# A four-stage graph network kernel: the order of ScalarE's side work, one read on another engine, and three start slots

## The chip, the cores and the metric

The kernel runs on one core of one Trainium2 chip. The metric is the device time of one execution in microseconds; the profiled execution also has a span, from its first to its last instruction, and every row of the trace is counted from the start of that span.

## The reference, cut to what matters

64 graphs of 128 nodes with 128 features each go through four stages, each a residual on a layer norm with relu. In short form:

```python
h = relu(layernorm(x)); x = x + gated_gnn(h, adj)     # five layers, below
h = relu(layernorm(x)); x = x + elu(gate * hom(h, adj) + (1 - gate) * h @ W_h)
h = relu(layernorm(x)); x = x + skeleton_gcn(h, adj)  # five groups of the first 25 nodes
h = relu(layernorm(x)); x = x + relu(norm(adj + I) @ (h @ W.T + b))

def gated_gnn(h, adj):
    for l in range(5):
        agg = einsum("bij,bid->bjd", adj != 0, h @ weight[l])
        i_r, i_z, i_n = split(agg @ w_ih.T + b_ih)
        h_r, h_z, h_n = split(h @ w_hh.T + b_hh)
        r, z = sigmoid(i_r + h_r), sigmoid(i_z + h_z)
        h = (1 - z) * tanh(i_n + r * h_n) + z * h
    return h

def skeleton_gcn(x, adj):            # for each group g of node indices
    A = adj[g][:, g] + I; An = dinv * A * dinv
    h = relu(An @ (x[g] @ W1[g]) + b1[g])
    out[g] += softmax(fusion_w)[g] * relu(An @ (h @ W2[g]) + b2[g])
```

All of it is float32; the gate products of the first stage are split into a high and a low fp32r half, three products each.

## The kernel before

**Rounds, steps, slots.** The graphs go in four rounds (r) of 16. A round has 20 steps: five layers times four quads of four graphs. Step n of the 80 does one quad's gated layer on all engines, and beside it two slots of other work, the even slot 2n and the odd slot 2n + 1. `due(slot, lead, at, pace, units)` (L223) returns the work that falls into a slot: the constants at L24 to L33 are start slots inside a round, pace 2 puts the four quads two slots apart, lead 1 means one round (40 slots) later. The second to fourth stage of round r so run beside the gated layers of round r + 1, and those of the last round in a tail behind step 79. The order of work on each engine is written out by hand; engines meet through semaphores.

**A step on TensorE** (L659): the H product `state_product(H_BANK)`, the R and the Z product of the state, the transposes of the next quad's state (`turn_h`, L390), the even slot, the three products of the message (R, Z, I), the next quad's aggregation (L399), the odd slot. The R product waits for `rh_ready` of the step before (VectorE, L1353). The transposes and products of the second and third stage that use the H bank (`turn_out` L456, `turn_zone` L518, `l2_conv2` L566, `turn_back` L578) wait until ScalarE has evicted H (`hb_ready`, L901).

**A step on ScalarE** (L899): evict H (L901), the odd slot of the step before, the copy of the turned state (L872), the even slot, the high half of the state (L876), tanh of R, tanh of Z, copy of the aggregate (L880), tanh of I (L915), and then a part of the odd slot ahead of the next eviction: the linear reads of the second stage and the norms (`ahead_of_eviction`, L891). In the odd slots the rest comes behind the eviction: exp (L760, L764), support and hidden reads (L792, L798, L805), packing (L783), norms of the next round's input (L704), adjacency reads (L718), normT reads (L724).

**A step on VectorE** (L1365): the even slot, then `rh` (L1353), the sum for tanh of I (L1356), the low half of the aggregate (L1346), `zh`, `hd` and the new state `h` (L1329, L1337, L1342), then the odd slot.

**The third stage.** Nine tiles of packed graphs (L26: `SUPPORT`) go through TensorE, a tile at a time: support (L531), read by ScalarE (L792), hidden product (L542) one slot later, read by ScalarE (L798), second support (L555) another slot later, read by ScalarE (`read_support2`, L805), second convolution (L566) in the next even slot but one or sooner (L27: `CONV2`). The second support is made in slots 11, 13, 14, 15, 17, 18, 19, 20 and 21, the second convolution runs in 12, 14, 16 (two tiles), 18, 20 (two) and 22 (two).

**Degrees and bias rows.** VectorE sums the degrees of the skeleton groups (`group_degrees`, L1072) in slot 18 of each round, GpSimd takes their power (L951), and VectorE builds the normalised blocks in slots 22 and 24 (`group_blocks`, L1096). `make_bias_rows` (L1112) runs once, in slot 9 of the first round.

Of the kernel before, what the change touches and what calls it, by code (L numbers as in the profile page):

```python
# [24 lines left out]
STATS2, NORM2, TURN2, PACK_EARLY, PACK_LATE = 6, 7, 8, 11, 15  # L25
# [5 lines left out]
TURN_ADJ, DEGREES_ABS, DEGREES, GROUP_DEGREES, GROUP_BLOCKS, TURN_BLOCKS = 22, 12, 17, 18, 22, (27, 29)  # L31
DEGREE_NORMS, ADD_IDENTITY, MASK_ROUND, LAST_NORMS, BIAS_ROWS = 26, 31, 34, 38, 9
# [3 lines left out]
def graph_stack(nc, x, adj, nodemask, conv_w, w_ih, w_hh, b_ih, b_hh, theta, W_h, W_t, b_t,  # L36
# [26 lines left out]
    with ctx:  # L63
# [633 lines left out]
        def _(act):  # L697
# [104 lines left out]
            def read_support2(r, k):  # L802
                n = TILES[k][3]
                act.wait_ge(sem["l2_sup2"], r * NT + k + 1)
                nc.scalar.activation(sup2[0:n, k % 2, :], C_BANK[0:n, 0:128], ACT.Copy).then_inc(sem["l2_sup2_read"], 1)  # L805

# [22 lines left out]
            def beside(slot):  # L829
# [5 lines left out]
                for r, q in due(slot, 1, TURN1):  # L835
                    l1_read_turned(r, q)
                for r, k, _ in second_conv(slot)[-1:]:
                    act.wait_ge(sem["l2_conv2"], r * NT + k + 1)
# [4 lines left out]
                for r, k in tile_at(slot, 2):  # L843
                    read_support2(r, k)
# [8 lines left out]
                if slot % 2 == 0:  # L853
                    norms_beside(slot)
# [4 lines left out]
                for half in range(2):  # L859
                    for r, q in due(slot, -1, NORM0 + half):  # L860
# [21 lines left out]
            def norms_beside(slot):  # L882
                for r, q in due(slot, 1, NORM2):
                    zone_norm(r, q)
                for half in range(2):
                    for r, q in due(slot, 1, NORM1 + half):
                        norm_relu(1, r, q, x_res, xn, range(2 * half, 2 * half + 2))
                    for r, q in due(slot, 1, NORM3 + half):
                        norm_relu(3, r, q, x_res, xn, range(2 * half, 2 * half + 2))

            def ahead_of_eviction(slot):  # L891

                for r, q in due(slot, 1, LINEAR1):
                    l1_read_linear(r, q)
                norms_beside(slot)

            turned_h(0)
            aggregate_hi(0)
            for n in range(ALL):  # L899
                act.wait_ge(sem["gates_h"], n + 1)  # L900
                nc.scalar.activation(rh[:], H_BANK[:], ACT.Identity, bias=bhh[:, 2:3]).then_inc(sem["hb_ready"], 1)  # L901
                beside(2 * n - 1)
# [13 lines left out]
                ahead_of_eviction(2 * n + 1)  # L916
            for n in range(ALL, ALL + TAIL_STEPS):
                beside(2 * n - 1)
                beside(2 * n)
                ahead_of_eviction(2 * n + 1)  # L920
            beside(2 * (ALL + TAIL_STEPS) - 1)
# [312 lines left out]

# [153 lines left out]
```

## Time and profile before

| | |
|---|---|
| median of 3 runs | 735.29 us (734.84 to 735.64) |
| profiled execution | 734.84 us, span 733.0 us |
| mean granted TensorE clock | 0.994 |

The page of the profile gives the busy time of each engine and, in 40 equal slices of the span, its busy share in tenths. PE is TensorE's matmul, PEld its weight load, DVE VectorE, ACT ScalarE, POOL GpSimd. The ends of matmuls are modelled, so a busy PE is not PE at its peak. In the list of waits a line reads: who waited, for whom, total us, times, longest. In the timeline a line reads: start in us, duration in us, engine, source line, operation, output and inputs, count; in square brackets the idle time of the engine just before it and what ended it.

### The profile page before, as it was taken

To read this page: it belongs to the slowest core of one execution; us is meant where nothing else is said; L and a number is where in the kernel's file an instruction comes from. 1 tells how busy PE (TensorE), PEld (TensorE's weight loads), DVE (VectorE), ACT (ScalarE), POOL (GpSimd) and SP (SyncE) were. 2 spreads that over 40 slices of the span, in tenths; PEclk is the share of its full clock that TensorE was granted. 3 is DMA by queue.
4 is the path that set the end of the run, shared out by engine and by line. 5 is a ranking of instruction groups with operands and counts; after the bars stand their busy time and mean duration, and the time that the engine had idled before them with its cause. 6 is when DMAs were issued, how large, how long until landed. Compare 5 with 4: busy or idle time off the path is not lost.

```text
span 733.0 us, 12659 instructions
## 1 busy us (share of the span) xinstructions
PE 684.8 (93%) x4226; PEld 587.3 (80%) x4226; DVE 564.6 (77%) x1362; ACT 541.5 (74%) x1167; POOL 300.4 (41%) x427
## 2 busy tenths in 40 slices
PE   3999899989999989989999999989999998989986
PEld 2787788879888779878978868879878887978766
DVE  4689986888978886789988886798886786787334
ACT  5577788668788878667878978657888768647653
POOL 4322435464335443573244534573334225642412
PEclk9999999999999999999999999999999999999999
DMA  6520011200000020410000020110000000110001
GB/s 162 126 80 1 2 30 32 58 1 4 6 4 1 1 61 2 130 44 2 5 7 1 2 61 1 59 59 2 6 6 1 1 1 1 58 58 5 9 1 58
DMA packets 47624, 21.10 MB, mean 29 GB/s; under 512 B 9032, under 2 KB 47560, under 8 KB 47560
## 3 DMA queue, kind: packets, MB, share of 16 engines
q1 hardware_dynamic: 47560, 20.29, 10.3%
q8 instruction: 35, 0.57, 0.3%
q14 instruction: 29, 0.24, 0.1%
HBM read 15.27 MB, written 4.19 MB: 27 GB/s over the span
## 4 chain that ended last, share of the span: by engine, by line
PE 55%; DVE 19%; ACT 14%; issue 6%; POOL 4%; DMA 1%; DVEq 0%; SPq 0%; POOLq 0%; ACTq 0%
PE bank L404 9%; PE bank L406 9%; PE bank L405 9%; PE bank L399 6%; DVE rh L1353 3%; PE bank L390 3%; ACT x_in L704 2%; ACT xn L704 2%; DVE bank L1356 2%; PE bank L592 2%; PE bank L604 2%; PE bank L607 2%; POOL rstd L945 2%; ACT rh L901 2%; PE bank L555 2%
## 5 line engine op out<-in xcount | busy, mean ns | idle before, releaser
L961 POOL TENSOR_TENSOR h_lo<-h,h_hi 128x512 fp32r<-128x512 f32 x64 | 82.6, 1291 | 243.2 <-ACT h_hi L876 243.2
L1353 DVE SCALAR_TENSOR_TENSOR rh<-bank,rh 128x512 f32<-128x512 f32 x80 | 55.0, 688 | 87.0 <-ACT bank L909 86.9
L404 PE MATMUL bank<-h_hi,whh_hi 128*128 128x512 f32 x240 | 105.8, 441 | 12.9 <-DVE rh L1353 11.9
L404 PE MATMUL bank<-g_hi,wc_hi 128*128 128x512 f32 x240 | 102.6, 427 | 0.0
L406 PE MATMUL bank<-h_lo,whh_hi 128*128 128x512 f32 x240 | 95.0, 396 | 0.0
L405 PE MATMUL bank<-h_hi,whh_lo 128*128 128x512 f32 x240 | 94.5, 394 | 0.0
L406 PE MATMUL bank<-g_lo,wc_hi 128*128 128x512 f32 x240 | 94.4, 393 | 0.0
L405 PE MATMUL bank<-g_hi,wc_lo 128*128 128x512 f32 x240 | 93.7, 391 | 0.0
L399 PEld LDWEIGHTS bank<-edge,hn 128*128 128x128 f32 x640 | 83.6, 191 | 8.4 <-DVE edge L1061 2.0
L915 ACT ACTIVATE bank<-bank,bih 128x512 f32<-128x512 f32 x80 | 52.9, 661 | 45.2 <-DVE bank L1356 45.1
L399 PE MATMUL bank<-edge,hn 128*128 128x128 f32 x640 | 84.3, 274 | 1.6 <-DVE edge L1061 1.6
L704 ACT ACTIVATE xn<-x_res,shift,rstd 128x128 f32<-128x128 f32 x128 | 55.6, 487 | 34.0 <-POOL shift L947 34.0
L942 POOL TENSOR_TENSOR var_eps<-mv,eps_ln 128x4 f32<-128x4 f32 (+1 forms) x64 | 18.9, 295 | 141.2 <-DVE mv L1053 127.8
L404 PEld LDWEIGHTS bank<-h_hi,whh_hi 128*128 128x128 f32 x240 | 45.4, 189 | 29.6 <-DVE rh L1353 21.9
L880 ACT ACTIVATE g_hi<-bank 128x512 fp32r<-128x512 f32 x80 | 47.9, 599 | 28.4 <-PE bank L399 28.1
L872 ACT ACTIVATE hn<-bank 128x512 f32<-128x512 f32 x80 | 47.6, 596 | 22.6 <-PE bank L390 22.5
L1346 DVE TENSOR_TENSOR g_lo<-bank,g_hi 128x512 fp32r<-128x512 f32 x80 | 54.8, 685 | 11.5 <-ACT g_hi L880 11.3
L945 POOL TENSOR_TENSOR rstd<-var_eps,neg_half 128x4 f32<-128x4 f32 (+1 forms) x64 | 60.6, 947 | 5.0
L901 ACT ACTIVATE rh<-bank,bhh 128x512 f32<-128x512 f32 x80 | 54.7, 684 | 8.8 <-PE bank L406 8.6
L1342 DVE SCALAR_TENSOR_TENSOR h<-zh,hd 128x512 f32<-128x512 f32 x80 | 57.1, 714 | 2.8
L1356 DVE SCALAR_TENSOR_TENSOR bank<-rh,bank 128x512 f32<-128x512 f32 x80 | 55.7, 696 | 2.7
L911 ACT ACTIVATE gz<-bank,brz 128x512 f32<-128x512 f32 x80 | 55.1, 688 | 0.3
(168 smaller groups left out, 1668.1 us busy)
## 6 DMA issues: line engine op xcount, KB each, us to landing
x_in<-in_x SPq DMA_DIRECT2D x8, 512.0 KB, 5.4
adj_in<-in_adj SPq DMA_DIRECT2D x8, 512.0 KB, 5.0
x_res<-in_x SPq DMA_DIRECT2D x16, 256.0 KB, 2.8
out_x<-x_res SPq DMA_DIRECT2D x16, 256.0 KB, 2.3
xz<-x_res SPq DMA_DIRECT2D x16, 50.0 KB
w_sb<-in_L_gnn_W SPq DMA_DIRECT2D x1, 640.0 KB, 5.2
w_sb<-in_L_gnn_W SPq DMA_DIRECT2D x5, 128.0 KB, 5.1
rows<-in_adj SPq DMA_DIRECT2D x32, 0.6 KB
```

What stands on the lines that cost most here:

```text
L399: last = nc.tensor.matmul(TG[:, j * 128:(j + 1) * 128], hn[:, j, :], edge[:, q * QUAD + j, :], start=True, stop=True)
L404: nc.tensor.matmul(dst[:], w_hi, m_hi, start=start, stop=False)
L405: nc.tensor.matmul(dst[:], w_lo, m_hi, start=False, stop=False)
L406: return nc.tensor.matmul(dst[:], w_hi, m_lo, start=False, stop=stop)
L704: last = nc.scalar.activation(dst[:, b, :], src[:, b, :], ACT.Relu, bias=shift[i][:, b:b + 1], scale=rstd[i][:, b:b + 1])
L901: nc.scalar.activation(rh[:], H_BANK[:], ACT.Identity, bias=bhh[:, 2:3]).then_inc(sem["hb_ready"], 1)
L911: nc.scalar.activation(gz[n % 2][:], Z_BANK[:], ACT.Tanh, bias=brz[:, 1:2], scale=0.5).then_inc(sem["z_ready"], 1)
L945: nc.gpsimd.tensor_tensor(rstd[i][0:p, c], var_eps[i][0:p, c], neg_half[0:p, c], ALU.pow).then_inc(sem[f"ln{L}_pow"], 1)
L961: nc.gpsimd.tensor_tensor(h_lo[q][:], h[q][:], h_hi[q][:].bitcast(f32), ALU.subtract).then_inc(sem["h_lo_new"], 1)
L1342: nc.vector.scalar_tensor_tensor(h[q][:], zh[:], 0.5, hd[:], ALU.mult, ALU.subtract).then_inc(sem["h_new"], 1)
L1353: nc.vector.scalar_tensor_tensor(rh[:], R_BANK[:], 1.0, rh[:], ALU.add, ALU.mult).then_inc(sem["rh_ready"], 1)
L1356: nc.vector.scalar_tensor_tensor(I_BANK[:], rh[:], 0.5, I_BANK[:], ALU.mult, ALU.add).then_inc(sem["pre_ready"], 1)
```

## The change

ScalarE: `ahead_of_eviction` and `norms_beside` go; the whole odd slot (`beside(2 * n + 1)`) runs right behind tanh of I, ahead of the next eviction of H. Inside a slot the linear reads of the second stage stand behind its turned reads, and the norms stand where `norms_beside` was called. `read_support2` leaves ScalarE and becomes a `tensor_copy` in VectorE's slot, behind `l1_gate` and ahead of the group additions. The group degrees start in slot 20 instead of 18, the bias rows are made in slot 20 instead of 9 (the constant is 24, the test is `BIAS_ROWS - 4`), and the two halves of the blocks are built in slots 22 and 23 instead of 22 and 24.

```diff
--- before.py
+++ after.py
@@ -28,8 +28,8 @@
 BACK, AGGR3, NORM3, AGGREGATE3, LINEAR3, SCALE3, FINISH3 = 24, 25, 26, 28, 29, 30, 31
 SCALE_LAST = 12
 
-TURN_ADJ, DEGREES_ABS, DEGREES, GROUP_DEGREES, GROUP_BLOCKS, TURN_BLOCKS = 22, 12, 17, 18, 22, (27, 29)
-DEGREE_NORMS, ADD_IDENTITY, MASK_ROUND, LAST_NORMS, BIAS_ROWS = 26, 31, 34, 38, 9
+TURN_ADJ, DEGREES_ABS, DEGREES, GROUP_DEGREES, GROUP_BLOCKS, TURN_BLOCKS = 22, 12, 17, 20, 22, (27, 29)
+DEGREE_NORMS, ADD_IDENTITY, MASK_ROUND, LAST_NORMS, BIAS_ROWS = 26, 31, 34, 38, 24
 STATS0, AGGR0, NORM0, TURN0, EDGES, SPLIT = 13, 14, 16, 26, 33, 35
 
 
@@ -799,11 +799,6 @@
                                                 bias=b1_sb[:, g, e:e + 1])
                 last.then_inc(sem["l2_hid_read"], 1)
 
-            def read_support2(r, k):
-                n = TILES[k][3]
-                act.wait_ge(sem["l2_sup2"], r * NT + k + 1)
-                nc.scalar.activation(sup2[0:n, k % 2, :], C_BANK[0:n, 0:128], ACT.Copy).then_inc(sem["l2_sup2_read"], 1)
-
             def read_group(r, k, at):
 
                 g, b0, G, n = TILES[k]
@@ -834,14 +829,14 @@
                     nc.scalar.activation(fexp[:], fw[:], ACT.Exp, bias=fmax[:]).then_inc(sem["fexp_done"], 1)
                 for r, q in due(slot, 1, TURN1):
                     l1_read_turned(r, q)
+                for r, q in due(slot, 1, LINEAR1):
+                    l1_read_linear(r, q)
                 for r, k, _ in second_conv(slot)[-1:]:
                     act.wait_ge(sem["l2_conv2"], r * NT + k + 1)
                 for r, q in due(slot, 1, TURN2):
                     read_zone(r, q)
                 for r, k, at in second_conv(slot):
                     read_group(r, k, at)
-                for r, k in tile_at(slot, 2):
-                    read_support2(r, k)
                 for r, k in tile_at(slot, 1):
                     read_hidden(r, k)
                 for r, k in tile_at(slot, 0):
@@ -850,13 +845,17 @@
                     read_last_sum(r, q)
                 for r, q in due(slot, 1, EXP1):
                     l1_exp(r, q)
-                if slot % 2 == 0:
-                    norms_beside(slot)
+                for r, q in due(slot, 1, NORM2):
+                    zone_norm(r, q)
                 for r, _ in due(slot, 1, PACK_EARLY, units=1):
                     pack_groups(r, SMALL[:1])
                 for r, _ in due(slot, 1, PACK_LATE, units=1):
                     pack_groups(r, SMALL[1:])
                 for half in range(2):
+                    for r, q in due(slot, 1, NORM1 + half):
+                        norm_relu(1, r, q, x_res, xn, range(2 * half, 2 * half + 2))
+                    for r, q in due(slot, 1, NORM3 + half):
+                        norm_relu(3, r, q, x_res, xn, range(2 * half, 2 * half + 2))
                     for r, q in due(slot, -1, NORM0 + half):
                         norm_relu(0, r, q, x_in, x_in, range(2 * half, 2 * half + 2))
                 for r, q in due(slot, 0, TURN_ADJ, pace=1):
@@ -879,27 +878,11 @@
                 act.wait_ge(sem["g_made"], n + 1)
                 nc.scalar.activation(g_hi[:], TG[:], ACT.Copy).then_inc(sem["g_hi_ready"], 1)
 
-            def norms_beside(slot):
-                for r, q in due(slot, 1, NORM2):
-                    zone_norm(r, q)
-                for half in range(2):
-                    for r, q in due(slot, 1, NORM1 + half):
-                        norm_relu(1, r, q, x_res, xn, range(2 * half, 2 * half + 2))
-                    for r, q in due(slot, 1, NORM3 + half):
-                        norm_relu(3, r, q, x_res, xn, range(2 * half, 2 * half + 2))
-
-            def ahead_of_eviction(slot):
-
-                for r, q in due(slot, 1, LINEAR1):
-                    l1_read_linear(r, q)
-                norms_beside(slot)
-
             turned_h(0)
             aggregate_hi(0)
             for n in range(ALL):
                 act.wait_ge(sem["gates_h"], n + 1)
                 nc.scalar.activation(rh[:], H_BANK[:], ACT.Identity, bias=bhh[:, 2:3]).then_inc(sem["hb_ready"], 1)
-                beside(2 * n - 1)
                 if n + 1 < ALL:
                     turned_h(n + 1)
                 beside(2 * n)
@@ -913,12 +896,10 @@
                     aggregate_hi(n + 1)
                 act.wait_ge(sem["pre_ready"], n + 1)
                 nc.scalar.activation(I_BANK[:], I_BANK[:], ACT.Tanh, bias=bih[:, 2:3]).then_inc(sem["n_ready"], 1)
-                ahead_of_eviction(2 * n + 1)
+                beside(2 * n + 1)
             for n in range(ALL, ALL + TAIL_STEPS):
-                beside(2 * n - 1)
                 beside(2 * n)
-                ahead_of_eviction(2 * n + 1)
-            beside(2 * (ALL + TAIL_STEPS) - 1)
+                beside(2 * n + 1)
 
 
         @block.gpsimd
@@ -1232,6 +1213,11 @@
                 pause(dve, "dve_passed")
                 nc.vector.bn_aggr(mv[2][0:PACKED, q, :], stats[2][0:PACKED, q, :]).then_inc(sem["ln2_mv"], 1)
 
+            def read_support2(r, k):
+                n = TILES[k][3]
+                dve.wait_ge(sem["l2_sup2"], r * NT + k + 1)
+                nc.vector.tensor_copy(sup2[0:n, k % 2, :], C_BANK[0:n, 0:128]).then_inc(sem["l2_sup2_read"], 1)
+
             def add_group(r, k):
                 g, b0, G, n = TILES[k]
                 if g == 0:
@@ -1293,6 +1279,8 @@
                     l1_finish(r, q)
                 for r, q in due(slot, 1, GATE1):
                     l1_gate(r, q)
+                for r, k in tile_at(slot, 2):
+                    read_support2(r, k)
                 for r, k, _ in second_conv(slot):
                     add_group(r, k)
                 for r, q in due(slot, 1, SCALE3):
@@ -1313,11 +1301,11 @@
                     degrees_abs(r, q)
                 for r, q in due(slot, 0, DEGREES):
                     degrees(r, q)
-                if slot == BIAS_ROWS:
+                if slot == BIAS_ROWS - 4:
                     make_bias_rows()
                 for r, _ in due(slot, 0, GROUP_DEGREES, units=1):
                     group_degrees(r)
-                for r, half in due(slot, 0, GROUP_BLOCKS, pace=2, units=2):
+                for r, half in due(slot, 0, GROUP_BLOCKS, pace=1, units=2):
                     if half == 0:
                         group_norms(r)
                     group_blocks(r, half)
```

## Rows read from the trace of the kernel before

**Rows 1.** The page: busy time by engine, and the granted clock in 40 slices.

```profile
PE 684.8 (93%) x4226; PEld 587.3 (80%) x4226; DVE 564.6 (77%) x1362; ACT 541.5 (74%) x1167; POOL 300.4 (41%) x427
...
PEclk9999999999999999999999999999999999999999
```

**Rows 2.** Windows: start:end, length, busy us and count by engine, clock, DMA share, GB/s.

```profile
158.86:328.10 169.24, 163.35 (x1031) 141.33 (x1031) 139.44 (x331) 132.68 (x292) 75.06 (x105) 1.00 0.10 27
```

**Rows 3.** The list of waits, whole span.

```profile
DVE rh L1353 <- ACT bank L909: 86.9, 56, 3.3
...
PE bank L404 <- DVE rh L1353: 11.9, 12, 2.3
...
ACT rh L901 <- PE bank L406: 8.6, 13, 1.3
...
PE bank L578 <- ACT rh L901: 2.1, 3, 0.7
...
PE bank L518 <- ACT rh L901: 1.2, 3, 0.4
```

**Rows 4.** Timelines of ScalarE and TensorE, slots 8 and 10 of the second round.

```profile
194.06 0.63 ACT L764 ACTIVATE ex<-neg 128x512 f32<-128x512 f32 x1
...
194.44 0.25 PE L518 MATMUL bank<-ident,xz 100*128 100x100 f32 x1
...
200.94 0.68 ACT L901 ACTIVATE rh<-bank,bhh 128x512 f32<-128x512 f32 x1
...
202.44 0.63 ACT L764 ACTIVATE ex<-neg 128x512 f32<-128x512 f32 x1
...
201.76 0.28 PE L518 MATMUL bank<-ident,xz 100*128 100x100 f32 x1 [0.39 <-ACT rh L901]
```

**Rows 5.** Groups of instructions (two), then timelines of VectorE and TensorE, slots 16 to 22.

```profile
L805 ACT ACTIVATE sup<-bank 100x128 f32<-100x128 f32 x16 | 4.3, 269 | 1.3 <-PE bank L555 1.3
...
L1145 DVE COPY w3T<-bank 128x128 f32<-128x128 f32 x1 | 0.3, 278 | 0.0
...
224.48 0.69 DVE L1342 SCALAR_TENSOR_TENSOR h<-zh,hd 128x512 f32<-128x512 f32 x1
...
224.31 0.59 PE L566 MATMUL bank<-normT,sup 72*128 72x72 f32 x4
...
240.95 1.58 DVE L1342 SCALAR_TENSOR_TENSOR h<-zh,hd 128x512 f32<-128x512 f32 x1
...
240.63 0.60 PE L566 MATMUL bank<-normT,sup 72*128 72x72 f32 x4
...
248.97 0.69 DVE L1342 SCALAR_TENSOR_TENSOR h<-zh,hd 128x512 f32<-128x512 f32 x1
...
248.50 0.69 PE L566 MATMUL bank<-normT,sup 96*128 96x96 f32 x4
```

**Rows 6.** Timelines of ScalarE and TensorE, slots 24 to 30 of the second round.

```profile
256.92 0.66 PE L344 MATMUL bank<-ident,adj_in 128*128 128x128 f32 x4 [0.61 <-ACT adjT L718]
...
272.99 0.99 ACT L724 ACTIVATE normT<-bank,dinv 100x100 f32<-100x100 f32 x4
...
273.14 0.64 PE L578 MATMUL bank<-ident,fused 128*25 128x128 f32 x4 [0.69 <-ACT rh L901]
...
281.64 1.23 ACT L724 ACTIVATE normT<-bank,dinv 100x100 f32<-100x100 f32 x5
```

**Rows 7.** First round: VectorE's and TensorE's timeline, and the windows of two steps.

```profile
57.68 0.22 DVE L1115 TENSOR_SCALAR ones_r<-ident 128x128 fp32r<-128x128 f32 x1
...
60.02 0.61 DVE L1126 SCALAR_TENSOR_TENSOR bias_rows<-blocks,ident 128x128 fp32r<-128x128 f32 x2
...
85.98 0.57 PE L404 MATMUL bank<-h_hi,whh_hi 128*128 128x512 f32 x1 [2.26 <-DVE rh L1353]
...
72.37:77.97 5.60, 5.60 (x31) 4.48 (x30) 5.39 (x16) 4.94 (x10) 2.55 (x5) 1.00 0.00 1
...
85.98:93.16 7.18, 7.18 (x30) 5.98 (x31) 5.83 (x16) 5.55 (x11) 2.90 (x4) 0.76 0.00 0
```

## The prediction

> **What bounds the kernel now.** I read the busy shares first. TensorE is busy for 93% of the span, VectorE for 77%, ScalarE for 74%, and the granted clock is full in every slice [rows 1]. A busy TensorE is not by itself a bound, so I turned to the stretches: the second round of 20 steps takes 169.2 us, of which TensorE shows 163.4 us of work in 1,031 matmuls (the third round repeats this to 0.4 us) [rows 2]. That leaves some 6 us of visible idle time per round. The list of waits says what ends it: mostly VectorE's `rh` (11.9 us over the kernel), then ScalarE's eviction of the H bank (2.1 us of L578, 1.2 us of L518) [rows 3]. ScalarE ends 86 us of VectorE's idle time, but VectorE idle in front of L1353 costs nothing while TensorE has work queued [rows 3]. So the kernel is a TensorE queue with small holes. Taking work off ScalarE can give back at most those holes; whatever makes TensorE wait in a place where it does not wait now is paid in full. The four edits are therefore judged by one question: which semaphore will TensorE meet later than today?
>
> **Odd slots ahead of the H eviction.** In step n ScalarE runs tanh of I, then (before) evicts H for step n+1, then does the odd slot's other reads. After, all of the odd slot comes first. ScalarE's work is the same; its order against L901 is not. TensorE waits for `hb_ready` in the even slots that reuse the H bank: 8 to 14 (L518), 12 to 22 (L566), 24 to 30 (L578), 36 to 2 (L456). I take the second round, which the other two copy.
> - Slot 8: the eviction ends at 193.51; the two activations of L760/L764 (193.41 to 194.69, 1.28 us) now come first, so it ends near 194.8, and the turn that starts at 194.44 waits 0.3 us [rows 4].
> - Slot 10: the support read and the same pair (201.51 to 203.07, about 1.5 us net of overlap) go ahead of an eviction that ends at 201.62; TensorE, which even now waits 0.39 us there, goes from 201.76 to about 203.2: 1.4 us [rows 4].
> - Slot 28: four normT reads (0.99 us) move ahead; TensorE already waits 0.69 us for exactly this eviction, so 0.9 us [rows 6]. Slot 30: five reads, 1.23 us, but there is 0.9 us of slack, 0.2 us [rows 6].
> - Slot 24: a norm and an adjacency read (1.4 us) move ahead of an eviction ending at 255.62. L578 goes from 255.68 to 257.0, but the adjacency read itself comes earlier and the 0.61 us wait at L344 goes; what is next late is VectorE, as today. Net 0.2 us [rows 6]. Slot 26 loses less than the waits behind it, which come from GpSimd and VectorE and absorb it: 0.
> - The slots -3 to 3 keep their order (the linear reads and norms were already ahead): 0. A gain is possible where ScalarE idles before L901; all of it is 8.6 us over 13 places and TensorE does not wait behind most: I take 0, at best 1 us a round [rows 3].
>
> **The second support read goes to VectorE.** Durations first: the ScalarE copies of 100x128 take 269 ns each, VectorE's existing copy of a 128x128 PSUM tile takes 278 ns [rows 5]. So 36 copies, 9.8 us, change engine at no change of length. The Trainium skill ("VectorE: DVE Perf Modes", Specifications) says that VectorE sits closer to SBUF and ScalarE closer to PSUM, which speaks against moving a PSUM read this way; by that rule alone each copy would be longer, by the rows it is 9 ns longer, which is nothing, and the sum goes by the rows.
>
> The place matters more. For a product made in an odd slot ScalarE read right behind the H eviction. VectorE reads it only after `h` (L1342), the last of its five gate operations, and TensorE's next even slot starts with the second convolution L566 that needs it. By the rows, end of `h` plus 0.27 us against the start of L566 (its second tile where it has two, 0.2 us on); there are six such pairs a round, of which those of slots 16, 20 and 22 stand in the rows and the others were read in the same way [rows 5]:
> - slot 12: 209.28 gives 209.5 against 208.94. Here TensorE is already late by slots 8 and 10 and VectorE by less, so 0 (face value 0.6). Slot 14 has no such gap: 0.
> - slot 16: 225.17 gives 225.4 against 224.5: 0.9 us.
> - slot 18: 232.95 gives 233.2 against 232.39: 0.8 at face value. ScalarE's first work after L566 hangs on it too, and it is relieved of two 0.27 us copies, so 0.3 net.
> - slot 20: 242.53 gives 242.8 against 240.9: 1.9 at face value, but the degree work that delays this `h` leaves (below): 0.3.
> - slot 22: 249.66 gives 249.9 against 248.7: 1.2; 1.0 taken.
> These do not cancel later: TensorE is the queue that is never empty. In even slots (14, 18, 20) VectorE now waits for TensorE's product, with the group additions, statistics and degrees queued behind it; it idles 0.95 to 1.84 us before L1353 in such steps anyway (ScalarE's tanh comes last), so 0.
>
> **Degrees at slot 20, bias rows at slot 20, blocks at 22 and 23.** In the first round, `make_bias_rows` (57.68 to 60.55, 2.9 us [rows 7]) leaves slot 9. The step took 6.7 us where a plain one takes 5.5 to 5.6 [rows 7]; gain 1.1 us. Group degrees leave slot 18: `rh` at 85.23 made TensorE wait 2.26 us; the step behind it ran at a mean granted clock of 0.76, part of it at the lower level (1.2 GHz), and took 7.18 us where a plain one takes 5.5, so this cost 1.7 us [rows 7]. After, at slot 18, `rh` comes near 82.2 and the wait is 0.6. But at slots 19 and 20 VectorE has statistics, a degree sum, bn_aggr (1.8 us), then 2.9 us of bias rows and 1.9 us of group degrees, 6.6 us in a row between `h` and `rh`. `h` ends at 86.1 on the new time axis, `rh` starts at 92.6 and is done at 93.3, where TensorE wants it at 88.4: a wait of 4.9 us, and the clock falls again (1.7 us). The second half of the step compares 101.4 with 99.5 before: 1.9 us lost; 0.6 comes back where the adjacency read of slot 23 precedes the eviction. First round: +1.3 us (0 to +4: without a clock loss, or with two). In the other rounds the 2.0 to 2.7 us of group degrees go from a step where TensorE did not wait to one where `rh` at 245.72 already costs it 0.14: 0.2 us taken, 0 to 1. Blocks in slots 22 and 23 instead of 22 and 24: the same order on VectorE except that the second half now precedes the first zone residual; the sum in front of `rh` at 261.05 is the same: 0. GpSimd's power and SyncE's row loads follow one step later, with more than a round to spare.
>
> **Tail.** After step 79 nothing evicts H, so the order hardly changes, and the copy has the same length on either engine: 0, from -1 to +1 us.
>
> **Sum.** A round: 0.3 + 1.4 + 0.9 + 0.3 + 0.3 + 1.0 + 0.2 + 0.9 + 0.2 + 0.2 = 5.7 us, twice; the last round, in which VectorE's `h` of slot 16 isn't stretched, 4.5; with 1.3 for the first: 17.2 us. The profiled execution took 734.84 us (span 733.0), so 752.0; the median of the runs is 0.45 above it, so 752.5 us.
>
> **Rivals.**
> 1. Only the evictions count (chance 0.22). VectorE catches up, as it does at slot 12, and the support reads are hidden. A round costs 0.3 + 1.4 + 0.2 + 0.9 + 0.2 = 3.0, three make 9, plus 1.3: 745.6 us. For it: VectorE idles most before L1353 [rows 3]; against it: `h` is then still 3.3 us behind that `rh`.
> 2. The clock falls in every round (0.13). The rows show that a wait of 2.26 us was followed by the lower level [rows 7]. If the waits at slots 10 and 20 to 22 join up to such a length, each round pays another 1.7 us and the first round twice: 752.5 + 3 x 1.7 + 1.7 = 759 us. Against: between them TensorE has whole slots of work. The Trainium skill ("TensorE: Matmul & The Clock Gate", HAM oscillation) describes this pattern, a TensorE that waits in each turn of a loop and comes back at the lower clock every time; the single drop in this trace agrees with it so far.
> 3. It is faster (0.08). ScalarE's relief decides: with 9.8 us of copies gone and odd reads done while ScalarE would wait for the H product, `hb_ready` and the tanh of R come sooner, and the holes behind them close. Its price is bounded by the holes: 2.3 us a round of the waits on L901 and L1353 [rows 3], 0.5 in the first, so 734.8 - 7.4 + 0.5 = 728 us. It decides if L566 still finds its operand, that is if VectorE's `h` ends before L566 starts; in five of the six slots it ends after that, by up to 1.9 us [rows 5].
> 4. No difference (0.05): TensorE's queue absorbs the shifts and the first round balances; 735 to 736 us.
> The forecast itself has 0.52.
>
> **Numbers.** Range: from 742 us (rival 1 with slot 28 hidden) to 764 us (face values of all the terms, 10 us a round instead of 5.7, less what overlaps). It leaves out rivals 3 and 4 and a little on either side. What runs of this kernel can tell from no change is about 0.2% (1.5 us). Slower 0.87, same 0.05, faster 0.08.
>
> **What would show it.** In the profile after: L518 of slot 10 waits for ScalarE some 1.4 us longer; L566 waits for the VectorE copy of sup2 in slots 16 to 22, a row that does not exist today; L578 of slot 28 waits 1.6 us; L404 waits about 5 us once near 90 us, with the clock low behind it, and nothing near 60. Each middle round takes 174 to 176 us instead of 169. If L566 shows no wait for VectorE, rival 1 holds; if a round is shorter than 169 us, rival 3.

## The result, and the profile after

The changed kernel takes 747.0 us (median of 4 runs, 746.12 to 748.32) where the kernel before takes 735.46 us in its 4 runs: a ratio of 1.0154, 95% interval 1.0138 to 1.0172. It is slower by 11.5 us. The forecast said slower, 752.5 us with a range of 742 to 764; the time lies inside the range and 5.5 us under the forecast. The profiled execution took 748.27 us.

The page of the changed kernel, busy time by engine:

```profile
PE 686.7 (92%) x4226; PEld 589.6 (79%) x4226; DVE 562.7 (75%) x1398; ACT 539.2 (72%) x1131; POOL 300.7 (40%) x427
...
PEclk9999999999999999999999999999999999999999
```

Against [rows 1] 36 instructions have moved from ScalarE (1167 to 1131) to VectorE (1362 to 1398). TensorE has 2 us more busy time in a span that is 13.4 us longer: nothing was added, it waits more. The two middle rounds and the part behind step 79 in windows (start:end, length, busy us and count by engine, clock, DMA share, GB/s):

```profile
160.49:332.87 172.38, 163.37 (x1031) 141.86 (x1030) 137.65 (x340) 132.86 (x282) 74.53 (x105) 1.00 0.10 27
332.87:505.37 172.50, 163.50 (x1031) 141.84 (x1030) 137.56 (x340) 132.90 (x282) 74.55 (x105) 1.00 0.08 21
663.74:746.40 82.66, 69.32 (x461) 57.51 (x459) 41.19 (x134) 44.57 (x114) 27.04 (x52) 1.00 0.07 20
```

TensorE does the same 163.4 us of work in a round as in [rows 2], but a round takes 172.4 us and not 169.2; the clock is full in all three. The tail took 79.7 us before:

```profile
653.30:733.00 79.70, 68.44 (x461) 57.61 (x459) 38.92 (x125) 45.97 (x123) 26.07 (x52) 0.99 0.07 20
```

The table below is worked out from the traces: the start of tanh of R in steps 0, 20, 40, 60 and 79 cuts the span of each kernel into six parts (us). The four rows under the second are experiments, named below.

```
                        start   round 1  round 2  round 3  round 4  tail
before                  26.76   132.10   169.23   168.88   156.29   79.70
after                   28.40   132.09   172.39   172.50   158.37   82.61
e1_order_only           29.70   130.84   171.21   170.85   157.68   82.21
e2_support2_only        26.71   132.19   171.58   171.63   158.36   80.05
e3_slots_only           28.73   133.17   168.09   168.07   156.53   79.68
b2_first_round_order    26.80   129.52   168.09   168.03   156.56   79.68
```

1.6 us of the 13.4 us between the two profiled executions is the start, ahead of the changed work. It varies from one execution to the next: in two profiled executions of one and the same kernel, b2, it is 26.80 and 28.75 us, 1.95 of the 2.8 us between their spans. Single executions of the kernel before differ by up to 4 us, so medians are compared. The rest, 11.8 us, is the change: 0.0 + 3.2 + 3.6 + 2.1 + 2.9, and it agrees with the medians. The list of waits of the changed kernel (who waited, for whom, total us, times, longest):

```profile
PE bank L404 <- DVE rh L1341: 11.5, 9, 4.3
...
PE bank L578 <- ACT rh L885: 6.5, 5, 1.6
...
ACT rh L885 <- PE bank L406: 4.7, 4, 1.3
PE bank L469 <- ACT xn L704: 4.5, 7, 1.1
...
PE bank L566 <- DVE sup L1219: 2.9, 6, 0.8
...
PE bank L566 <- ACT rh L885: 2.0, 4, 0.7
```

ScalarE's relief is real: it waits for the H product only 4.7 us where it waited 8.6 [rows 3]. Little of it reaches TensorE, which in the second round waits 2.0 us for `rh` where it waited 2.7. And TensorE now waits 6.5 us instead of 2.1 at L578, it waits at L566 for VectorE's copy and for the H eviction (2.9 and 2.0 us, where before L566 waited 0.2 us for ScalarE's read and not at all for the eviction), and L469 waits 4.5 us for the norms (1.6 in the kernel before). In TensorE's timeline of the second round these are single places (start, duration, in brackets the idle time in front and what ended it):

```profile
176.90 0.66 PE L469 MATMUL bank<-ident,xn 128*128 128x128 f32 x4 [0.51 <-ACT xn L704]
...
203.73 0.28 PE L518 MATMUL bank<-ident,xz 100*128 100x100 f32 x1 [0.82 <-ACT rh L885]
...
227.74 0.47 PE L566 MATMUL bank<-normT,sup 100*128 100x100 f32 x2 [0.79 <-DVE sup L1219]
...
236.15 0.44 PE L566 MATMUL bank<-normT,sup 100*128 100x100 f32 x2 [0.32 <-ACT rh L885]
...
261.48 0.64 PE L578 MATMUL bank<-ident,fused 128*25 128x128 f32 x4 [0.87 <-ACT rh L885]
...
277.90 0.64 PE L578 MATMUL bank<-ident,fused 128*25 128x128 f32 x4 [1.58 <-ACT rh L885]
```

Slots 4, 10, 16, 18, 24 and 28, in this order. The wait in slot 28 is 0.9 us longer than in [rows 6], that in slot 10 0.4 us longer than in [rows 4]. In slot 22 L566 waits 0.69 us, again for the H eviction; in slot 20 it does not wait.

### The profile page after: what moved, and what is told of

The parts are those of the page before. It is cut to its first block, busy times and chain, and to the rows that moved or that the text cites. A ratio compares the mean times of both kernels' runs of the same rounds, so it can differ in the third digit from the quotient of the medians.

```text
span 746.4 us, 12659 instructions
## 1 busy us (share of the span) xinstructions
PE 686.7 (92%) x4226; PEld 589.6 (79%) x4226; DVE 562.7 (75%) x1398; ACT 539.2 (72%) x1131; POOL 300.7 (40%) x427
## 4 chain that ended last, share of the span: by engine, by line
PE 49%; DVE 22%; ACT 13%; POOL 8%; issue 7%; DMA 1%; DVEq 0%; SPq 0%; POOLq 0%; ACTq 0%
PE bank L404 8%; PE bank L406 8%; PE bank L405 8%; PE bank L399 6%; DVE rh L1341 3%; DVE zh L1317 3%; POOL rstd L926 2%; ACT xn L704 2%; DVE hd L1325 2%; PE bank L390 2%; PE bank L592 2%; PE bank L604 2%; PE bank L607 2%; PE bank L542 2%; POOL dis L970 2%
## 5 line engine op out<-in xcount | busy, mean ns | idle before, releaser
L942 POOL TENSOR_TENSOR h_lo<-h,h_hi 128x512 fp32r<-128x512 f32 x64 | 84.3, 1317 | 255.2 <-ACT h_hi L875 255.2
L404 PE MATMUL bank<-h_hi,whh_hi 128*128 128x512 f32 x240 | 105.8, 441 | 12.2 <-DVE rh L1341 11.5
```

What stands on the lines that cost most here:

```text
L404: nc.tensor.matmul(dst[:], w_hi, m_hi, start=start, stop=False)
L942: nc.gpsimd.tensor_tensor(h_lo[q][:], h[q][:], h_hi[q][:].bitcast(f32), ALU.subtract).then_inc(sem["h_lo_new"], 1)
```

## One part of the change at a time

**e1_order_only.** The kernel before with ScalarE's new order alone, that is both the place of the odd slot, shown here, and the new order inside a slot, where the norms stand behind exp.

```diff
-                beside(2 * n - 1)          # behind the eviction of H
...
-                ahead_of_eviction(2 * n + 1)
+                beside(2 * n + 1)          # behind tanh of I
```

> Only ScalarE's order is changed (the whole odd slot ahead of the next H eviction); the second support read stays on ScalarE and the three start slots stay. Theory A (the order costs by itself, at L469 behind exp, at L578 behind the normT reads, at L518, and in the tail where exp now precedes the second half of the norms): +5 to +8 us against before, of which 2.5 to 3 us in the tail. Rival B (the support read on VectorE and the degree slots carry the loss, the order is hidden): within 2 us of before.

Measured: 742.47 us, ratio 1.009 (1.0068 to 1.0112), against 735.4 us. In the second round of its trace TensorE waits for the H eviction in slots 10 (0.83 us), 18 (0.53), 22 (0.28), 24 (0.87), 26 (0.42) and 28 (1.58); before, only in slots 10 (0.39) and 28 (0.69).

**e2_support2_only.** The second support read on VectorE alone.

```diff
-                for r, k in tile_at(slot, 2):      # ScalarE
-                    read_support2(r, k)
...
+                for r, k in tile_at(slot, 2):      # VectorE, behind l1_gate
+                    read_support2(r, k)
```

> Only the second support read goes to VectorE; ScalarE's order and the start slots are those of before. Theory A: L566 waits behind VectorE's h in slots 12, 16, 18, 20 and 22, 1.2 to 2 us in slot 20 because the group degrees still stand at slot 18; +3 to +4 us in each of the two middle rounds, less in the last, +7 to +10 us in all, tail unchanged. Rival B (only the new order makes the read late, since it shifts ScalarE): under +3 us.

Measured: 743.51 us, ratio 1.0104 (1.0085 to 1.0123).

**e3_slots_only.** The three slots alone.

```diff
-GROUP_DEGREES = 18; BIAS_ROWS = 9; GROUP_BLOCKS with pace 2
+GROUP_DEGREES = 20; bias rows in slot 20; GROUP_BLOCKS with pace 1
```

> Only the three start slots are changed (group degrees 20, bias rows 20, second half of the blocks 23). Theory A: the first round loses 1 us (a wait of 4 to 5 us near 90 us with the clock low behind it, against 1.4 us won near 60 us and 2.9 us near 85 us); the middle rounds win up to 1 us each where the blocks are not stretched any more: -1 to +1 us. Rival B (the 4.3 us wait is most of the loss): +4 us or more.

Measured: 735.92 us, ratio 1.0004 (0.999 to 1.0018). The second round of the three, in windows of each kernel (e1, e2, e3):

```profile
160.53:331.74 171.21, 162.93 (x1031) 141.59 (x1030) 135.71 (x331) 133.97 (x291) 74.99 (x105) 1.00 0.10 27
```

```profile
158.91:330.49 171.58, 163.67 (x1031) 141.81 (x1031) 140.43 (x340) 132.47 (x282) 75.20 (x105) 1.00 0.10 27
```

```profile
161.90:329.99 168.09, 162.58 (x1031) 141.39 (x1030) 137.64 (x331) 132.83 (x291) 75.10 (x105) 1.00 0.10 28
```

The parts add. In the second round order, support read and slots give +2.0, +2.4 and -1.1, together +3.2, which is what the whole change gives; in the third they sum to 3.9 and the whole gives 3.6; in the first -1.3 + 0.1 + 1.1 = -0.1 against 0.0, in the tail 2.5 + 0.4 + 0.0 = 2.9 against 2.9. (In the fourth round they sum to 3.7 and the whole gives 2.1; see what stays open.) The median times say the same: +7.1, +8.1 and +0.5 (the last within what can be told) against +11.5; the sum is 4 us too high, of which the traces show 1.8 (nearly all in the fourth round) and the rest lies in the scatter of the starts and of medians of a few runs. So both large parts cost about the same, and the slots pay for themselves.

For the support read e2's TensorE timeline has the five places, slots 12, 16, 18, 20 and 22 of the second round, none of which waits in the kernel before:

```profile
209.57 0.47 PE L566 MATMUL bank<-normT,sup 100*128 100x100 f32 x2 [0.44 <-DVE sup L1231]
...
226.18 0.47 PE L566 MATMUL bank<-normT,sup 100*128 100x100 f32 x2 [0.74 <-DVE sup L1231]
...
234.58 0.43 PE L566 MATMUL bank<-normT,sup 100*128 100x100 f32 x2 [0.27 <-issue]
...
243.58 0.47 PE L566 MATMUL bank<-normT,sup 112*128 112x112 f32 x2 [0.30 <-DVE sup L1231]
...
251.65 0.46 PE L566 MATMUL bank<-normT,sup 96*128 96x96 f32 x2 [0.59 <-DVE sup L1231]
```

They sum to 2.3 us (one of them is put down to issue by the profile), what the round is longer by. The 1.2 to 2 us expected for slot 20 did not come: it is 0.30. This settles rival 1, that the support reads are hidden: they are not.

## Is it the engine, or the place in its queue?

**e6_support2_ahead_of_h.** The read stays on VectorE, but in odd slots it stands ahead of `hd` and `h` instead of behind `h` and the slot's first work. Everything else is as before.

```diff
                 (VectorE, in each step, behind zh)
+                for r, k in tile_at(2 * n + 1, 2):
+                    read_support2(r, k)
                 (then hd and h)
```

> The kernel before with the second support read on VectorE, but the odd slot's read issued ahead of hd and h instead of behind them. Theory A (the loss of 8.1 us is the place behind h, not the engine): L566 no longer waits, 0 to +2.5 us against before, the middle rounds at 169 to 170 us. Rival D (VectorE has no room for the copies, or a read of PSUM there is slow): +5 us or more.

Measured: 736.04 us, ratio 0.9997 (0.9983 to 1.0011). VectorE's timeline of e6 at the slot whose read cost 0.8 us in the changed kernel:

```profile
224.04 0.28 DVE L1231 COPY sup<-bank 100x128 f32<-100x128 f32 x1
224.24 0.67 DVE L1338 SCALAR_TENSOR_TENSOR hd<-gz,bank 128x512 f32<-128x512 f32 x1
224.95 0.69 DVE L1343 SCALAR_TENSOR_TENSOR h<-zh,hd 128x512 f32<-128x512 f32 x1
```

The same 36 copies of the same 0.28 us on the same engine cost 8.1 us behind `h` and 0.7 us, which is within what can be told from nothing, ahead of `hd`. L566 waits nowhere in its second round, which takes 168.48 us and is thus even shorter than the 169 to 170 expected. All that the read costs is its place.

## The norms, put back

**e4_after_norms_first.** The changed kernel, in which the norms of the second and fourth stage (`norm_relu(1)` and `norm_relu(3)`) stand ahead of exp and of the zone norm, that of the third stage, inside a slot. **e5_after_all_norms_first** puts the zone norm ahead of exp as well.

```diff
                 for r, k, in ... tile_at(slot, 0): ...
+                norm_relu(1, ...), norm_relu(3, ...)      # e4
                 l1_exp(r, q)
                 zone_norm(r, q)                           # e5: zone_norm, norms, then l1_exp
-                norm_relu(1, ...), norm_relu(3, ...)
```

> The changed kernel with one thing put back: inside a slot the norms of the second and fourth stage precede exp, as before. Theory A (exp ahead of the second half of the norm is what delays L469 by about 0.7 us in each round and costs the tail 2.4 to 2.9 us): 4 to 5 us faster than the changed kernel, +6.5 to +7.5 us against before, tail of 80 us instead of 82.7. Rival C (the tail is longer because of the copy on VectorE): less than 1.5 us faster than the changed kernel.

> The changed kernel with all norms (second, third and fourth stage) ahead of exp inside a slot. With only two of the three put back the tail went from 82.6 to 81.7 us, not to 80. Theory A (the third stage's norm, which now stands behind an exp that waits for VectorE, is the rest of the tail): tail 80.0 to 80.3 us, 1.3 to 1.8 us faster than with two put back, about +8.5 us against before. Rival C (the rest comes from the copy on VectorE or the linear reads): tail stays above 81.2 us.

Measured: 745.38 us (1.0129, 1.0108 to 1.0149) and 744.6 us (1.0114, 1.0088 to 1.014): 1.6 and 2.4 us below the changed kernel. I had expected 4 to 5 us of e4, and that missed. What came is 0.6 and 0.7 us in the middle rounds, 0.4 in the fourth, 1.0 us in the tail and another 1.1 there with e5 (81.65 and 80.59 us for 82.61). e5 missed too: a tail of 80.0 to 80.3 us and 1.3 to 1.8 us below e4 were expected, 80.59 and 0.8 us came. The tail shows it, ScalarE of the changed kernel and then of the kernel before at the same piece of work:

```profile
678.24 0.64 ACT L760 ACTIVATE neg<-mix 128x512 f32<-128x512 f32 x1
678.91 0.63 ACT L764 ACTIVATE ex<-neg 128x512 f32<-128x512 f32 x1
679.45 0.86 ACT L704 ACTIVATE xn<-x_res,shift,rstd 128x128 f32<-128x128 f32 x2
```

```profile
667.41 0.88 ACT L704 ACTIVATE xn<-x_res,shift,rstd 128x128 f32<-128x128 f32 x2
668.18 0.62 ACT L760 ACTIVATE neg<-mix 128x512 f32<-128x512 f32 x1
668.84 0.63 ACT L764 ACTIVATE ex<-neg 128x512 f32<-128x512 f32 x1
```

The second half of the norm stands behind 1.2 us of exp, and in TensorE's timeline of the changed kernel the transpose that wants it waits:

```profile
680.36 0.66 PE L469 MATMUL bank<-ident,xn 128*128 128x128 f32 x4 [0.67 <-ACT xn L704]
```

This is the edit that looked like nothing in the diff: the norms used to run right behind tanh of I in odd slots and ahead of the rest, now they run at the end of the slot.

## The first round, and a faster version

VectorE of the changed kernel between `h` of slot 19 and `rh` of slot 20:

```profile
86.89 0.69 DVE L1330 SCALAR_TENSOR_TENSOR h<-zh,hd 128x512 f32<-128x512 f32 x1
...
89.15 1.19 DVE L1096 TENSOR_SCALAR ones_r<-ident 128x128 fp32r<-128x128 f32 x1
...
91.61 0.61 DVE L1107 SCALAR_TENSOR_TENSOR bias_rows<-blocks,ident 128x128 fp32r<-128x128 f32 x2
92.14 0.57 DVE L1057 TENSOR_TENSOR rowsI<-rows,delta 100x100 f32<-100x100 f32 x5
...
93.67 0.69 DVE L1341 SCALAR_TENSOR_TENSOR rh<-bank,rh 128x512 f32<-128x512 f32 x1
```

and what TensorE makes of it:

```profile
94.42 0.74 PE L404 MATMUL bank<-h_hi,whh_hi 128*128 128x512 f32 x1 [4.28 <-DVE rh L1341]
```

**b1_bias_rows_late** keeps the new slots but moves the bias rows to slot 27 of the first round (their scratch is a tile that is free there); **b2_first_round_order** adds the new ScalarE order for the first round alone, where none of the work of the later stages can be delayed by it.

```diff
-BIAS_ROWS = 24                      # made in slot 20
+BIAS_ROWS = 27                      # made in slot 27 (b1)
...
-                beside(2 * n - 1)
+                if n > STEPS:
+                    beside(2 * n - 1)                     # b2
...
+                if n < STEPS:
+                    beside(2 * n + 1)                     # b2, behind tanh of I
```

> The kernel before with group degrees in slot 20 and blocks in slots 22 and 23 as in the change, and the bias rows in slot 27 of the first round (their scratch is another tile that is free there). Theory A (the 4.3 us wait near 90 us is the sum of bias rows and degrees in one gap; apart, each costs little): the first round 3 to 4 us shorter, the middle ones 0.8 to 1.1 us shorter, -4 to -6 us in all. Rival E (the degrees alone at slot 20 still make TensorE wait 2 us and lower the clock): -1 to -3 us.

> As the one with late bias rows, and in the first round alone (where no slot uses the H bank before slot 36) the whole odd slot ahead of the eviction. Theory A: the steps 11 to 14 are 0.1 to 0.4 us shorter each, 1.0 to 1.3 us in all, nothing lost later: -5 to -7 us against before. Rival: the same as the other one to 0.3 us.

Measured: b1 733.01 us, ratio 0.9961 (0.9946 to 0.9975); b2 730.68 us, 0.9934 (0.9913 to 0.9954), both faster than both kernels. The middle rounds take the 168.1 us of e3, and the step of slot 20 is 2.1 us longer than before instead of 5.2. Both gained less than expected. For b1 theory A said 4 to 6 us, of which 3 to 4 in the first round; it gained 2.3 us, and its first round is 0.8 us shorter. This is rival E's range, and its reason is in the trace: the group degrees alone still make TensorE wait 2.25 us for `rh`, and the clock falls behind it. b2 gained 4.6 us for 5 to 7. b2 once more, beside other runs of the kernel before:

> b2_first_round_order once more, beside b5 on the same chip, so that the two are compared with each other. Theory A: 730.2 to 731.2 us as in its first runs. Rival: its first runs lay low by their chip, and it comes out at b3's 732.5 us.

Measured: 732.85 us, ratio 0.9944 (0.9928 to 0.9961). The time misses theory A's 730.2 to 731.2 us and comes out at the rival's 732.5. Of the 2.2 us by which it is higher the kernel before beside it shows 1.1 (736.39 for 735.28). The gain over that kernel is 3.5 us where it was 4.6, and the two ratios lie within each other's interval: that b2 is faster than the kernel before repeats, by how much is open between these two.

These two profiles of one kernel hold the cleanest view of the clock. The same place of both, slots 22 and 23 of the first round, TensorE having waited 2.25 us in the one and 2.26 us in the other for `rh` just ahead. TensorE's timeline and the window of b2_first_round_order, then the same of b2_again:

```profile
90.79 0.50 PE L404 MATMUL bank<-h_hi,whh_hi 128*128 128x512 f32 x1 [2.25 <-DVE rh L1354]
```

```profile
92.16:98.10 5.94, 5.94 (x38) 5.17 (x37) 5.07 (x12) 5.47 (x13) 1.28 (x1) 1.00 0.00 0
```

```profile
92.74 0.50 PE L404 MATMUL bank<-h_hi,whh_hi 128*128 128x512 f32 x1 [2.26 <-DVE rh L1354]
```

```profile
94.12:100.10 5.98, 5.98 (x32) 5.37 (x30) 4.83 (x11) 5.06 (x11) 1.29 (x1) 0.71 0.00 0
```

One execution kept the full clock (granted 1.00), the other was granted 0.71 on average, part of it at the lower level (1.2 GHz), and its first round is 0.8 us longer (130.29 for 129.52). But b2_first_round_order lost the clock too, once, at the end of its third round, behind a wait of 1.35 us:

```profile
484.99 0.74 PE L404 MATMUL bank<-h_hi,whh_hi 128*128 128x512 f32 x1 [1.35 <-DVE rh L1354]
```

```profile
485.10:488.50 3.40, 3.40 (x10) 2.72 (x11) 3.37 (x10) 2.16 (x5) 3.26 (x3) 0.50 0.09 27
```

b2_again has the same wait of 1.35 us at 487.98 and keeps the full clock. Third and fourth round together take 324.6 us in both, so here the lower clock cost nothing.

**b3_all_three** adds e6's read to b2. **b4_exp_ahead_in_slot_7** adds to b3 that exp of the third quad stands ahead of the eviction. **b5_b2_with_exp_ahead** is b2 with that exp, without e6's read.

```diff
                 l1_read_linear(r, q)
+                if slot % SLOTS == EXP1 + 4 and slot < 2 * ALL:   # b4, b5
+                    l1_exp(r, q)
                 norms_beside(slot)
```

> The kernel before with the slots as changed and the bias rows in slot 27 of the first round (as b2), the new ScalarE order in the first round alone, and the second support's eviction left on VectorE but read there ahead of hd and h. Theory A (the parts add): 4.7 us below before for b2's part, and 1.5 to 2 us more from the 0.7 us by which each of the two middle rounds was shorter in the run with the read ahead of h: 728.5 to 730 us. Rival: the reads ahead of h clash with slots 19 and 20 and nothing is left of it: the time of b2, within 0.5 us.

> The same as b3 with one more edit: in slot 7 of the rounds with lead -1 the exp of the third quad stands ahead of the H eviction on ScalarE. Theory A: the step at slot 4 of the next round was 1.3 us shorter wherever that exp stood first, because the gated product of VectorE no longer runs beside GpSimd's h_lo (1.77 us there in the kernel before, 0.68 us in the changed one): 1.2 us a round less, at most 0.4 us of it given back at slot 8, so 2.5 to 3.5 us below b3. Rival: that gain belongs to the other exps and not to this one: the time of b3, within 0.6 us.

> The kernel of b2_first_round_order with the one edit that b4 added to b3: in slot 7 of the rounds with lead -1 the exp of the third quad ahead of the H eviction; the second support is read on ScalarE, behind the eviction, as before. Theory A: the gain of the exp (3.1 us between b3 and b4) is independent of the place of the support read, and the read ahead of h brings nothing beside it: 3.1 us below b2, so 727 to 728.3 us. Rival: the exp ahead of the eviction pays only where the support read has left ScalarE's odd slots: less than 1.5 us below b2.

Measured, each beside its own runs of the kernel before: b3 732.54 us, ratio 0.9951 (0.9932 to 0.997); b4 729.39 us, 0.9918 (0.9897 to 0.9939); b5 731.71 us, 0.9934 (0.9916 to 0.9952), against 732.85 for b2 on the same chip. b3's expectation missed: the read ahead of `h` adds nothing to b2 (its ratio is higher by 0.001 to 0.002; by the stages the middle rounds are 0.3 us shorter, the fourth 0.2 longer). b4 gave 3.15 us against b3, as theory A said, but b5 gave only 1.1 us of the 3.1 expected. That is the number of its rival, by which the exp pays only where the support read has left ScalarE; but in b5's third round it pays with the read on ScalarE (below), so that is not the reason either, and the traces say what is. VectorE and then GpSimd of the kernel before in step 24 (slots 8 and 9):

```profile
196.11 1.77 DVE L1212 SCALAR_TENSOR_TENSOR gated<-gate_th,diff 128x512 f32<-128x512 f32 x1
```

```profile
195.97 1.36 POOL L961 TENSOR_TENSOR h_lo<-h,h_hi 128x512 fp32r<-128x512 f32 x1 [5.40 <-ACT h_hi L876]
```

The same two in the changed kernel:

```profile
197.51 0.68 DVE L1193 SCALAR_TENSOR_TENSOR gated<-gate_th,diff 128x512 f32<-128x512 f32 x1
198.23 0.69 DVE L1196 SCALAR_TENSOR_TENSOR mix<-gated,hetS 128x512 f32<-128x512 f32 x1
```

```profile
198.26 1.80 POOL L942 TENSOR_TENSOR h_lo<-h,h_hi 128x512 fp32r<-128x512 f32 x1 [5.98 <-ACT h_hi L875]
```

`gated` takes 1.77 us where GpSimd's `h_lo` was 0.14 us ahead of it. In the changed kernel it has ended (198.19) before `h_lo` starts and takes 0.68 us. There `h_lo` meets the next VectorE product, `mix`, which started 0.03 us ahead of it: `mix` keeps its 0.69 us, and `h_lo` is the one that is longer (1.80 for 1.36), at no visible cost. In all 14 traces and each round behind the first this step takes 8.7 to 8.8 us where `gated` takes 1.8 and 7.2 to 7.7 where it takes 0.7. In b5 the same exp stands first in every round, and yet:

```profile
193.70 1.78 DVE L1217 SCALAR_TENSOR_TENSOR gated<-gate_th,diff 128x512 f32<-128x512 f32 x1
...
361.27 0.68 DVE L1217 SCALAR_TENSOR_TENSOR gated<-gate_th,diff 128x512 f32<-128x512 f32 x1
```

In the second round the two meet, in the third they don't, and that step is 8.75 us in the one and 7.24 us in the other. Who comes first is decided by some tenths of a microsecond of all that lies ahead: in b5's third round, as in e1, ScalarE's copy of the turned state and with it `h_hi` came 0.7 us later. b4 won in two rounds of three, b5 in one, and these three are the rounds in which an earlier meeting, that of the first `gated` of the round, went differently too (it took 0.7 to 0.8 us there and 1.46 to 1.48 in the other three). Two of the three stand right behind a stretch at the lower clock. b4 has the lowest time and ratio of all, but its margin over b2 lies in a coincidence of two engines. The earlier exp is not enough for it (b5's second and fourth round), nor is the other first meeting (b3's third round, b2's fourth: `gated` takes 1.8 us there); it came where both met.

## Why the prediction was right or wrong

**Right in direction and in place.** Slower was given 0.87, and the forecast's mechanism is what the parts show: TensorE meets later semaphores while little of ScalarE's relief reaches it. Four of the places have nearly the predicted size: slot 28 0.9 us (predicted 0.9), slot 16 0.79 us of wait (0.9), the clash at slot 20 of the first round 4.28 us of wait (4.9), the bias rows gone from slot 9 a gain of 1.46 us (1.1). Slot 18 is 0.3 as said, but L566 waits there for the H eviction, so the size was luck. So it is in slot 22: 0.69 us for the eviction, where 1.0 was predicted for the copy.

**Wrong in size: a middle round is 3.2 and 3.6 us longer, not 5.7, the fourth 2.1, not 4.5.** These terms.
- Slots 8 and 10, 1.7 us in the sum. The wait at slot 10 grew by 0.4 us and the step by 0.9, not 1.4. And in the step of slot 8, 1.3 us went away, because with the new order `gated` and `h_lo` no longer meet. The prediction took that stretch as given. Net for both -0.4 (e1). This is the largest error, 2.1 us a round.
- The other places of the order. The prediction had 1.3 us in slots 24, 28 and 30; e1's round is 2.0 us longer with the -0.4 above in it. Missing in the sum are the waits for the eviction at L566 in slots 18 and 22 and the norms below, and slot 24 waits 0.87 us where it had 0.2.
- Slots 22 and 24. The prediction put the slot moves at +0.2 a round, "the same order on VectorE". They gave -1.1: with the second half of the blocks one slot earlier, its five operations take 1.22 us and not 2.28. The timeline before (GpSimd, then VectorE), then VectorE's after:

```profile
258.81 1.28 POOL L961 TENSOR_TENSOR h_lo<-h,h_hi 128x512 fp32r<-128x512 f32 x1 [5.20 <-ACT h_hi L876]
```

```profile
258.84 2.28 DVE L1102 SCALAR_TENSOR_TENSOR blocks<-rowsI,dinv,gmask 100x100 f32<-100x100 f32 x5
261.05 0.67 DVE L1353 SCALAR_TENSOR_TENSOR rh<-bank,rh 128x512 f32<-128x512 f32 x1
```

```profile
261.90 1.22 DVE L1083 SCALAR_TENSOR_TENSOR blocks<-rowsI,dinv,gmask 100x100 f32<-100x100 f32 x5
```

  I had read the 2.28 us off the row as the price of the work; the work beside GpSimd was the price. The first of the five operations starts 0.03 us behind `h_lo` and takes 1.37 us, the others 0.28 to 0.32; after, no GpSimd product runs beside them. (That GpSimd is what stretches this one was not tried by itself.)
- Support reads, 2.5 us in the sum (slots 16, 18, 20, 22). Alone they cost 2.4 and 2.8 us in the middle rounds, so this term held as a total, with 1.9 us in those four slots of the second round and 0.44 in slot 12, which was put at 0 (0.10 us in the changed kernel).

**Missed altogether: the norms.** "The slots -3 to 3 keep their order: 0" is wrong. The order between slots was kept, but inside the slot exp came ahead of the second half of the norm. That is 0.7 us a round (e1: steps 21 to 23 each 0.23 us longer; in the changed kernel L469 waits 0.51 us at 176.90 where it did not) and, with the zone norm, 2.0 us of the tail.

**The tail: 0 predicted, +2.9 measured.** "After step 79 nothing evicts H, so the order hardly changes" looked at evictions only. e4 and e5 give back 1.0 and 1.1 us; the support read is worth 0.35 (e2); about 0.5 us is not explained.

**The first round: +1.3 predicted, 0.0 measured.** The slots alone cost 1.1 there (e3), where the sum had 1.9. The new order was to give back 0.6, at one adjacency read; it gains 1.3 us (e1), most of which had no term, in a round that has no later stages to delay. This is the part of rival 3, ScalarE's relief, that is real, and b2 keeps it.

**The rivals.** Rival 1's 745.6 us is nearer to the 747.0 than the forecast's 752.5, but by accident: its premise, hidden support reads, is refuted by e2's 8.1 us. Rival 2: in the changed kernel the clock did not fall in the middle rounds, granted 1.00 in both windows; the longest wait there is 1.6 us. (The slices of [rows 1] could not show that it is full throughout, as the prediction read them: a 9 is 90% or more, and the fall of [rows 7] lies under one.) The 1.7 us that the prediction took for a fall is not a fixed price: between the two profiles of b2 the fall near 94 us makes 0.8 us and the one at 485 us nothing. The Trainium skill ("TensorE: Matmul & The Clock Gate", HAM oscillation) tells of loops that lose the clock in each turn; no trace here shows that. In 6 of the 14 the clock fell once at the end of the third round and in one at the end of the second, each time behind the wait of 1.35 us for `rh` that stands there in every middle round (1.7 us in two of them); in all others the clock did not fall behind it. Rival 3: ScalarE waits 3.9 us less for the H product, but TensorE's wait for `rh` shrank by 0.6 us in the second round, where the rival closed holes of 2.3 us a round, and the condition it named, `h` ending ahead of L566, was not met.

**What stays open.** In the fourth round the parts sum to 3.7 us and the whole gives 2.1. Of these 1.6 us the traces place 1.0. In e2 and e3, but not in the changed kernel, steps 60 to 62 go up 0.7, down 1.3 and up 0.7 us, some 0.5 us in the sum of the two; each trace with this swap, and the ones of b3, b4 and b5 with it in steps 40 to 42, has a first `gated` of 0.7 to 1.0 us in that round, all others 1.44 to 1.48. And in e3 one operation of the first half of the blocks takes 1.31 us that takes 0.28 in the changed kernel, with 0.4 us of the difference in steps 70 to 72. Both look like the same meeting of VectorE and GpSimd; that was not tested by itself, and 0.6 us is not placed.

## To carry to other kernels

Where engines run hand-written queues, cost a moved read by who waits for it and by what stands ahead of it, and not by its engine: the same 36 copies cost 8.1 us or nothing. Take the order inside a slot as seriously as that between slots, and read the tail with the same care as the rounds, since it has no other work to cover a late operation. Before taking a duration off a row, look whether it is the operation's own: the two stretched rows of this kernel hid some 2 us a round that a small shift gives back or takes.

## What the runs showed of the hardware

A 128x512 VectorE product whose two inputs lie in SBUF takes 0.68 us alone and 1.77 us beside a GpSimd product that started 0.14 us sooner (`gated`). Where the VectorE product starts 0.03 us ahead it keeps its 0.69 us, and GpSimd's takes 1.80 us instead of 1.28 to 1.36 (`mix` and `h_lo`). `rh`, with one input in PSUM, keeps its 0.69 us in the middle of that same `h_lo` (at 198.84). The Trainium skill ("SBUF — State Buffer", Who interferes with whom) says that a VectorE instruction with two SBUF inputs contends with a GpSimd one that reads SBUF, and that issue order decides which of them is held up; these rows agree.

A wait of 2.25 us ahead of the same matmul was followed by the lower clock in one execution and not in another of the same kernel, and so was a wait of 1.35 us, in the other one of the two. The price was 0.8 us at the first place and nothing at the second; what decides whether the clock falls these runs do not show.
